# Attention scores as 32-row matmuls, two groups of heads issued together

**Profile.** The page is one execution under the profiler, slowest core; times in us unless marked ns, Lnnn a source line. Parts: engine busy times, 40 slices in busy tenths (PEclk is TensorE's granted clock), DMA queues, the critical chain, the costliest instruction groups (busy, mean ns, idle before and its releaser), DMA issues.

```text
span 986.0 us, 20343 instructions
## 1 busy us (share of the span) xinstructions
PE 930.4 (94%) x5840; PEld 764.7 (78%) x5840; DVE 660.4 (67%) x1781; ACT 640.4 (65%) x2282; POOL 196.4 (20%) x496
## 2 busy tenths in 40 slices
PE   5999999859999999988999999999998899999996
PEld 3777776548999999985777777777776799999995
DVE  5899997346333446678888888999995844343434
ACT  4899997534444444435999999999995434444442
POOL 1443443231000001112222322322323000000000
PEclk9999999889999999998999999999998999999998
DMA  8500000000000000000000000000000000000000
GB/s 238 150 2 0 0 0 2 1 1 1 2 0 0 1 1 1 0 0 1 2 1 0 0 0 2 1 1 0 0 0 1 1 1 12 1 11 1 0 11 11
DMA packets 15509, 11.22 MB, mean 11 GB/s; under 512 B 4376, under 2 KB 13920, under 8 KB 15456
## 3 DMA queue, kind: packets, MB, share of 16 engines
q1 hardware_dynamic: 11632, 7.17, 2.7%
q10 hardware_dynamic: 3824, 3.41, 1.1%
HBM read 9.53 MB, written 1.05 MB: 11 GB/s over the span
## 4 chain that ended last, share of the span: by engine, by line
PE 73%; ACT 13%; DVE 8%; issue 3%; DMA 2%; ACTq 1%; DVEq 0%; POOL 0%; POOLq 0%
PE bank L986 23%; PE bank L383 10%; ACT probs L529 7%; PE bank L975 6%; PE bank L977 6%; PE bank L976 6%; PE bank L390 5%; PE bank L405 5%; PE bank L381 3%; ACT probsT_hi L500 2%; DMA w_raw<-in_L_ffn_W 2%; DVE neg_max L560 2%; ACT o_raw L518 1%; PE bank L1014 1%; PE bank L740 1%
## 5 line engine op out<-in xcount | busy, mean ns | idle before, releaser
L1038 ACT ACTIVATE probs<-bank,wT 128x512 f32<-128x512 f32 x256 | 173.5, 688 | 210.0 <-PE bank L977 208.3
L529 ACT ACTIVATE probs<-bank,neg_max 128x128 f32<-128x128 f32 x768 | 272.5, 375 | 28.2 <-DVE neg_max L560 25.3
L986 PEld LDWEIGHTS bank<-w,probs 128*128 128x128 f32 x2048 | 247.2, 192 | 14.1 <-issue 2.6
L1134 DVE SCALAR_TENSOR_TENSOR w_raw<-bank,w_raw 128x128 f32<-128x128 f32 x464 | 130.7, 344 | 186.7 <-PE bank L986 186.2
L986 PE MATMUL bank<-w,probs 128*128 128x128 f32 x2048 | 248.6, 276 | 3.3 <-DVE w_raw L1132 2.2
L383 PE MATMUL bank<-kj,qg 128*128 128x512 f32 x384 | 199.0, 600 | 0.0
L529 ACT ACTIVATION_READ_ACCUMULATOR probs<-bank,neg_max 128x1 f32 x768 | 163.8, 213 | 0.0
L560 DVE TENSOR_REDUCE neg_max<-bank 128x4 f32<-128x512 f32 x192 | 131.8, 686 | 28.4 <-PE bank L383 21.7
L566 DVE TENSOR_TENSOR probsT_lo<-bank,probsT_hi 128x512 fp32r<-128x512 f32 x192 | 132.1, 688 | 20.7 <-ACT probsT_hi L500 19.0
L390 PE MATMUL bank<-ident,probs 128*128 128x128 f32 x768 | 119.0, 277 | 5.7 <-ACT probs L529 5.2
L500 ACT ACTIVATE probsT_hi<-bank 128x512 fp32r<-128x512 f32 x192 | 118.5, 617 | 0.5 <-PE bank L390 0.5
(11 more groups left out here) (181 smaller groups left out, 1114.7 us busy)
## 6 DMA issues: line engine op xcount, KB each, us to landing
w_raw<-in_L_ffn_W ACTq DMA_DIRECT2D x1, 2048.0 KB, 19.6
x_all<-in_x SPq DMA_DIRECT2D x4, 256.0 KB, 9.3
w_raw<-in_L_ffn_W ACTq DMA_DIRECT2D x1, 1024.0 KB, 11.2
out<-raw SPq DMA_DIRECT2D x4, 256.0 KB, 2.3
ctx_all<-in_ctx SPq DMA_DIRECT2D x1, 768.0 KB
w_qkv<-in_L_attn_w_qkv ACTq DMA_DIRECT2D x1, 192.0 KB, 3.3
ident<-in_ident SPq DMA_DIRECT2D x1, 64.0 KB, 3.5
causal<-in_causal SPq DMA_DIRECT2D x1, 64.0 KB, 3.1
```

The source lines that it names most:

```text
L529: ins = nc.scalar.activation(probs[:, g, j, :], bank[slot(g, 2)][:, j * 128:(j + 1) * 128], ACT.Exp, bias=neg_max[:, g, j:j + 1], accum_ou ...
L986: last = nc.tensor.matmul(bank[4 + e % 2][:, cols(b)], hid[:, e % 2, c, cols(b)], p.w2[:, e, c, :], start=(c == 0), stop=(c == 1))
L1038: nc.scalar.activation(hid[:, e % 2, c, :], bank[2 * (e % 2) + c][:], ACT.Relu, bias=p.b1[:, 2 * e + c:2 * e + c + 1]).then_inc(p.h, 1)
```

**Timings so far.**

- time before, median of 2 runs: 984.36 us (982.82 to 985.89)
- span of the profiled execution: 986.0 us
- TensorE busy: 930.4 us (94%)
- VectorE busy: 660.4 us (67%)
- ScalarE busy: 640.4 us (65%)
- GpSimd busy: 196.4 us (20%)
- TensorE on the chain that ended last: 73%
- ScalarE on that chain: 13%

**Computes.**

```python
# L0_attn (causal), L1_attn (causal), L1_xattn (keys and values from ctx_768, no mask)
q, k, v = heads(x @ w_qkv + b_qkv)                       # 16 heads, D = 8
scores = einsum('bhtd,bhsd->bhts', q, k) / sqrt(D)       # 128 x 128 per head
scores = where(causal, scores, -inf)
y = einsum('bhts,bhsd->bhtd', softmax(scores), v)
x = layernorm(x + y @ w_out + b_out)
```

**Modification.** The 16 heads are put in another order by permuting, on the host, the columns of the query and key weights and biases, so that the four heads of unit g lie on rows 32 g to 32 g + 31 of the queries and keys. Queries are then kept once (`qs`, 128 columns) in place of four masked copies, and the scores of a unit are a matmul over its 32 rows only. Scores are issued at even g for two units at once, first both masks, then both matmuls; the wait in front is for the exponentials of unit u-1.

```diff
-                need(pe, p.exp, u - 1)
+                need(pe, p.exp, u)
+                both = (g, g + 1)
                 if layer.causal:
-                    nc.tensor.matmul(bank[slot(g, 2)][:], ident_r[:],
-                                     causal_r[:].unsqueeze(1).broadcast_to([128, HU, 128]), start=True, stop=False)
-                nc.tensor.matmul(bank[slot(g, 2)][:], qg[:, par, g, :], kj[:, par].rearrange("p a b -> p (a b)"),
-                                 start=not layer.causal, stop=True).then_inc(p.scores, 1)
+                    for k in both:
+                        nc.tensor.matmul(bank[slot(k, 2)][:], ident_r[:],
+                                         causal_r[:].unsqueeze(1).broadcast_to([128, HU, 128]), start=True, stop=False)
+                for k in both:
+                    rows = slice(32 * k, 32 * k + 32)
+                    nc.tensor.matmul(bank[slot(k, 2)][:], qs[rows, par, :],
+                                     kj[rows, par].rearrange("p a b -> p (a b)"),
+                                     start=not layer.causal, stop=True).then_inc(p.scores, 1)
...
-                    if real(i, p.n):
+                    if real(i, p.n) and g % 2 == 0:
                         scores(i, g, par, l)
...
-                        nc.vector.scalar_tensor_tensor(
-                            qg[:, n], bank[6][:, 0:128].unsqueeze(1).broadcast_to([128, UN, 128]), layer.bq[:, 0:1],
-                            sel_q[:], ALU.add, ALU.mult)
+                        nc.vector.tensor_scalar(qs[:, n, :], bank[6][:, 0:128], layer.bq[:, 0:1], D ** -0.5,
+                                                ALU.add, ALU.mult)
...
-    sel = np.zeros((128, 2, UN), np.float32)
-    h = p // D
-    f, s, m, k = h // 8, h // 4 % 2, h // 2 % 2, h % 2
-    sel[:, 0, :] = ((2 * f + m)[:, None] == np.arange(UN)) * np.float32(D ** -0.5)
-    sel[:, 1, :] = (2 * k + s)[:, None] == np.arange(HU)
+    j = p % 32 // D
+    sel = (2 * (j % 2) + j // 2)[:, None] == np.arange(HU)
...
+def by_tile(given):
+
+    at = np.arange(C).reshape(2, 2, 2, 2, D).transpose(0, 2, 1, 3, 4).reshape(-1)
+    both = np.concatenate([at, C + at, np.arange(2 * C, 3 * C)])
+    changed = {"L0_attn_w_qkv": given["L0_attn_w_qkv"][:, both], "L0_attn_b_qkv": given["L0_attn_b_qkv"][both]}
```

More of the change, by code:

```diff
@@ L58, in decoder @@
         causal_r = sb("causal_r", [128, 128], F32R)
-        sel = sb("sel", [128, 2, UN])
-        sel_q = sb("sel_q", [128, UN, 128])
+        sel = sb("sel", [128, UN])
         sel_k = sb("sel_k", [128, HU, 128])
@@ L113, in decoder @@
         cT = sb("cT", [CTX, 2, 128])
-        qg = sb("qg", [128, 2, UN, 128])
+        qs = sb("qs", [128, 2, 128])
         kj = sb("kj", [128, 2, HU, 128])
@@ L135, in decoder @@
         rs = sb("rs", [128, 2, 1])
-        xgT = qg[:].rearrange("p h b c -> p h (b c)")
+        xgT = sb("xgT", [128, 2, GB * 128])
         x1T = sb("x1T", [128, 2, GB * 128])
@@ L225, in decoder @@
         LATE = 16 * len(late_sp)
-        CONSTS = 14
+        CONSTS = 13
         class Layer:
@@ L1273, in _ @@
             dve.wait_ge(s_first, FIRST)
-            nc.vector.tensor_copy(sel_q[:], sel[:, 0, :].unsqueeze(2).broadcast_to([128, UN, 128])).then_inc(s_const, 1)
-            nc.vector.tensor_copy(sel_k[:], sel[:, 1, :].unsqueeze(2).broadcast_to([128, HU, 128])).then_inc(s_const, 1)
+            nc.vector.tensor_copy(sel_k[:], sel[:].unsqueeze(2).broadcast_to([128, HU, 128])).then_inc(s_const, 1)
             nc.vector.tensor_copy(ident_r[:], ident[:]).then_inc(s_const, 1)
@@ L1317, in constants @@
         "causal": np.where(p[:, None] >= p[None, :], 0.0, -BIG).astype(np.float32),
-        "sel": sel,
+        "sel": sel.astype(np.float32),
         "rank0": np.arange(E0, 0, -1).astype(np.float32),
@@ L1321, in constants @@
     }
+def by_tile(given):
+    at = np.arange(C).reshape(2, 2, 2, 2, D).transpose(0, 2, 1, 3, 4).reshape(-1)
+    both = np.concatenate([at, C + at, np.arange(2 * C, 3 * C)])
+    changed = {"L0_attn_w_qkv": given["L0_attn_w_qkv"][:, both], "L0_attn_b_qkv": given["L0_attn_b_qkv"][both]}
+    for name in ("L1_attn_Wq", "L1_attn_Wk"):
+        changed[name] = given[name][at]
+    for name in ("L1_xattn_wq", "L1_xattn_wk"):
+        changed[name] = given[name][:, at]
+    for name in ("L1_xattn_bq", "L1_xattn_bk"):
+        changed[name] = given[name][at]
+    return {name: np.ascontiguousarray(v) for name, v in changed.items()}
 def kernel(**inputs):
@@ L1330 @@
     given = {name: np.ascontiguousarray(inputs[name]) for name in _INS}
-    for name, v in {**given, **constants()}.items():
+    for name, v in {**given, **by_tile(given), **constants()}.items():
         arrays[f"in_{name}"] = v
```

**Predicted.** Bound by the pair's wait, which drains both score banks: 984 us plus 125 (32 causal sequences times 3.9) and 45 (16 cross times 2.8) gives 1154; clock and gap filling offset. Predicted 1150 us, range 1095 to 1205.

**Effect.** The kernel now needs 20.2% more time.

The changed kernel takes 1183.77 us (1179.15 to 1188.39, 2 runs) against 984.36 us: a ratio of 1.2015, 95% interval 1.1949 to 1.2081. It is slower by 199 us. The profiled execution has a span of 1177.3 us.

The account below looks back on a forecast made before the run.

Parts of the forecast that it names:

- main cause: Attention scores: a pair waits for the exponentials of unit u-1, not u-2, so both banks drain before either is refilled.
- The ring, 13.3 us in a causal sequence: Causal attentions: two pairs of 5.9 us, output copy 0.77, VectorE some 0.7; 13.3 us a sequence against 9.4, 125 us over 32.
- 2.5 us were put down: Causal pair, mask start to exponentials: 2.10 us as before, second mask 0.32, semaphore about 0.1; ScalarE has only a 0.6 us copy.
- VectorE's work ahead of the second maximum: Attention: VectorE's normalising or key operation stands ahead of a pair's second maximum, adding some 0.7 us a sequence in all.
- The cross-attention, 12.1 us a sequence: Cross-attention has no masks, so twice 0.64 us less than causal: 12.1 us a sequence, 2.8 more each, 45 us over 16.
- A lower clock: TensorE's clock drops once it idles, as seen outside attention, adding some 10 to 20 us.
- gaps filled better than drawn: In-order engines fill the gaps better than drawn, taking away as much as the 10 to 20 us of the lower clock.
- The matmul saving: Attention scores: two matmuls, about 0.85 us of issue each, may run side by side; the saving lies off the chain.
- VectorE's query operation: Attention, once a sequence: the change drops two thirds of this 0.74 us operation.
- The strongest way to the other side: Copies, values, transposes fill the gap; 48 sequences lose 0.5 us each: 960 us. Chance of faster by over 2%: 0.05.

**Why the prediction was right.**

The prediction said 1150 us (1095 to 1205), slower; 1183.77 us was measured. Its main cause holds. Its sum, 1154 us, is 30 us short, most of it in the cross-attention and the clock.

**The main cause is the longer wait that drains both score banks.** The changed kernel starts the scores of an even unit (four heads) only when the exponentials of the unit just before have ended, where it used to wait for those of two units before. With that one wait changed in the kernel before, and nothing else, it took 1177.89 us, ratio 1.1957 (1.1924 to 1.1990); the full change gave 1.2015 (1.1949 to 1.2081). With pairs issued on full rows but each unit keeping its own wait, it took 1030.11 us. The wait opens a ring through three engines (mask, scores, maximum, exponentials), and until its scores come round ScalarE, 28.1 of 30 us busy before, has little to do. Its idle time ahead of exponentials grew from 28.2 to 91.6 us, ahead of the copy of transposed tokens from 21.7 to 87.1, and ahead of the copies of probabilities from 0.5 to 21.4: 150 us together. With the one wait changed alone they are 134.2, 64.6 and 3.1 us, 152 more than before. From the groups of the kernel before and then of the changed kernel (busy us, mean ns, idle us before and what ended it):

```profile
L529 ACT ACTIVATE probs<-bank,neg_max 128x128 f32<-128x128 f32 x768 | 272.5, 375 | 28.2 <-DVE neg_max L560 25.3
...
L500 ACT ACTIVATE probsT_hi<-bank 128x512 fp32r<-128x512 f32 x192 | 118.5, 617 | 0.5 <-PE bank L390 0.5
...
L508 ACT ACTIVATE xT<-bank 128x128 f32<-128x128 f32 x48 | 13.9, 290 | 21.7 <-PE bank L427 21.6
```

```profile
L533 ACT ACTIVATE probs<-bank,neg_max 128x128 f32<-128x128 f32 x768 | 271.2, 366 | 91.6 <-DVE neg_max L564 89.4
...
L504 ACT ACTIVATE probsT_hi<-bank 128x512 fp32r<-128x512 f32 x192 | 116.0, 604 | 21.4 <-PE bank L394 20.4
...
L512 ACT ACTIVATE xT<-bank 128x128 f32<-128x128 f32 x48 | 13.1, 273 | 87.1 <-PE bank L431 87.0
```

The wait is enough for the loss, but taking it out again doesn't undo the change. With pairs on 32 rows, each unit with its own wait and its mask directly ahead of its scores, the kernel took 1132.33 us, ratio 1.1475 (1.1428 to 1.1522). TensorE, busy for 29.09 of 30 us there, was then the limit, and the 32 rows cost 102 us, as the same order on full rows took 1030.11. Behind the longer wait they cost next to nothing (1183.77 against 1182.35 us), so the losses don't add. The wait alone, with the masks still ahead of both matmuls, was not taken out of the changed kernel.

**The ring, 13.3 us in a causal sequence: right, with errors that cancel.** Measured were 13.4 and 13.6, against 9.4 before, so 131 us for the 32 causal sequences where 125 were forecast. From the end of the exponentials to the start of the next pair's, 2.5 us were put down; in the sequence from 120.70 to 134.00 us it was 2.83 (122.20 to 125.03) and 2.60 (128.74 to 131.34). The longer one holds the copy of the transposed tokens, which the sum left out: ScalarE does it ahead of the exponentials, and its transpose stands behind the pair's scores. In exchange, VectorE's work ahead of the second maximum, put at 0.7 us, cost little: the second exponentials of the first pair began 2.21 us after the first ones (125.03 to 127.24), where exponentials and copy alone make 1.99.

**The cross-attention, 12.1 us a sequence: the step that was mis-sized.** It measured 13.0 against 9.1 before, 62 us for 16 sequences where 45 were forecast: 17 of the 30 us. The forecast's own steps give 12.0 us, 2.6 above the 9.4 of before, so 3 of its 45 us are a slip. Taking off the masks does save, as the second part of the stage shows. From the changed kernel, the query operation in two parts of the cross-attention (first and last start) and the windows of the same two parts (stretch, length, busy us by engine with instructions, clock, DMA share, GB/s):

```profile
L592 DVE TENSOR_SCALAR qs<-bank,bq x11: 344/345/346, 725.7 to 860.2; 128x128 f32<-128x128 f32 x11
...
L592 DVE TENSOR_SCALAR qs<-bank,bq x6: 343/344/348, 860.2 to 920.1; 128x128 f32<-128x128 f32 x6
```

```profile
725.70:860.20 134.50, 109.17 (x538) 81.12 (x535) 80.07 (x182) 92.04 (x411) 28.07 (x90) 0.77 0.00 1
860.20:920.10 59.90, 44.03 (x261) 33.39 (x262) 39.85 (x91) 45.73 (x207) 13.64 (x43) 0.91 0.00 0
```

Ten sequences took 13.45 us each at a clock of 0.77, and the next five 12.0 at 0.91. So the ring without masks was drawn about right, and what it lacked goes with the clock: ten times 1.45 us is 15 us, an estimate from these rows. Two copies, not one, also wait for transposes behind the scores (774.95 and 775.12 us). From the changed kernel's timeline, a pair at half clock and the next at full clock, each with its first maximum:

```profile
772.43 1.86 PE L386 MATMUL bank<-kj,qs 32*128 32x512 f32 x4 [2.09 <-ACT probs L533]
...
774.26 0.69 DVE L564 TENSOR_REDUCE neg_max<-bank 128x4 f32<-128x512 f32 x1 [2.53 <-PE bank L386]
...
779.88 1.13 PE L386 MATMUL bank<-kj,qs 32*128 32x512 f32 x4
...
781.04 0.69 DVE L564 TENSOR_REDUCE neg_max<-bank 128x4 f32<-128x512 f32 x1 [2.12 <-PE bank L386]
```

**A lower clock, 10 to 20 us, set off in full against gaps filled better than drawn: the right direction, probably too small.** In those two pairs the scores reached their maximum after 1.83 us at half clock and 1.16 at full. If each of 48 sequences had one such pair, that alone would be 32 us, an estimate from these two. No run held the clock fixed, so its share isn't settled. Nor is it the main cause: with the full-row pairs the clock was 0.946 over the span instead of 0.888, and the time was 1182.35 us all the same.

**The matmul saving is off the chain: right, but not for nothing.** Two matmuls on different rows ended in 1.13 us where full-row ones took 1.88. The prediction missed that 32-row matmuls have a price of their own: issued singly with the old waits the kernel took 1058.55 us, ratio 1.0723 (1.0684 to 1.0761). The weight loads around them no longer run under the matmuls (1.46 instead of 1.17 us from the mask to the matmul after the scores, 0.29 more), and some 40 us at half clock in the second attention come on top. The Trainium skill, "TensorEngine Tiling (Array Packing)", under "Key Properties", says that changing the tiling mode drains TensorE and that separate tiles work in parallel; both agree with these runs, in the 0.29 us and the 1.13 us. The Trainium skill, "TensorE: Matmul & The Clock Gate", under "Why this matters for your kernels", says that a single matmul of 32 rows takes as long as one of 128 and that only running several at once gains. A unit's two records took 1.12 us on 32 rows against 1.02 on 128, so here it was slightly longer. In the changed kernel neither shows in the time: pairs behind the longer wait took 1184 us on 32 rows and 1182 on 128. Whether price and gain cancel or both lie off the ring was not separated, as the clock differed too.

**VectorE's query operation** (bias and scale of a sequence's queries) fell from 0.74 to 0.34 us, by a little over half and not by the two thirds forecast. VectorE's busy time fell from 660 to 636 us and no time came of it, as it isn't on the ring.

**The strongest way to the other side**, gaps filled by copies, values and transposes for 960 us, did not come about: ScalarE was busy for only 20.0 of the 30 us from 90 to 120.

**What to carry to other kernels.**

Before work that shares two buffers is grouped, look at what its wait becomes. If both buffers must be empty before either is refilled, the double buffering is gone, and the full latency of the ring through the engines counts again; here one wait moved by one unit cost 19.6%. Look also at what stands around matmuls on part of the rows: issued one unit at a time between full-row ones they cost 7%, a stretch of some 40 us at half clock included, and in pairs behind the longer wait their running side by side bought nothing (1184 against 1182 us). No run here shows a case in which the pairing paid.

**What the runs showed of the hardware.**

- 32-row matmuls between 128-row ones cost 0.29 us a unit in the causal attention, because the loads of the next weights waited for the scores to end (load and matmul both start at 106.85 us).
- Two 32-row matmuls on different rows and into different banks ran side by side: four records in 1.13 us at full clock, 1.86 at half.
- At like busy time the clock mostly stood lower with 32-row work: in the three windows of 30 us between 60 and 150 us it was 0.83, 0.83 and 0.85 with TensorE busy for 22.9 to 24.9 us, and 0.94, 0.84 and 0.94 with full rows and one longer wait, busy for 22.8 to 24.7 us. With 32-row matmuls one at a time it even stayed at 0.50 for some 40 us at the start of the second attention while TensorE showed no idle time. Why was not tried.
- In the changed kernel's cross-attention a sequence took 13.45 us where the clock was 0.77 and 12.0 us where it was 0.91.
